# A graph network on one core: the degree factor moves into the first gather pass, and three VectorE passes beside the list placement are cut into seven pieces

## What was changed

The factor `dis` of a node's own row is applied by ScalarE when it empties a bank of the first gather pass (eight activations of 128x64 in place of one copy of 128x512). The norm in the placement drops its multiplication by `dis`, adds `x` in the first step of the unit instead of the second, and the three two-operand passes (add, subtract the mean, multiply by the reciprocal deviation) become seven instructions of 128x256 each. The two reductions stay whole.

```diff
+        pieces = [slice(n * QUAD, (n + 1) * QUAD) for n in range(UQ)]
...
                     if c >= 1:
                         dve.wait_ge(s_c, c)
-                    nc.vector.tensor_tensor(value[:, :, :], got_a[h][:, :, :],
-                                            bc(K["dis"][:, c * CH:(c + 1) * CH].unsqueeze(2), [P, CH, D]), ALU.mult
-                                            ).then_inc(s_v, 1)
-                if n == 1:
-                    dve.wait_ge(s_v, c + 1)
-                    nc.vector.tensor_tensor(value[:, :, :], value[:, :, :], got_x[h][:, :, :], ALU.add
-                                            ).then_inc(s_value, 1)
+                    for p in pieces:
+                        op = nc.vector.tensor_tensor(value[:, p, :], got_a[h][:, p, :], got_x[h][:, p, :], ALU.add)
+                    op.then_inc(s_value, 1)
...
-                    nc.vector.tensor_tensor(cent[:, :, :], value[:, :, :], bc(mean[:, :].unsqueeze(2), [P, CH, D]),
-                                            ALU.subtract).then_inc(s_c, 1)
+                    for p in pieces:
+                        op = nc.vector.tensor_tensor(cent[:, p, :], value[:, p, :],
+                                                     bc(mean[:, p].unsqueeze(2), [P, QUAD, D]), ALU.subtract)
+                    op.then_inc(s_c, 1)
...
-                    nc.vector.tensor_tensor(result[h][:, :, :], cent[:, :, :],
-                                            bc(rstd[:, :].unsqueeze(2), [P, CH, D]), ALU.mult).then_inc(s_done, 1)
+                    for p in pieces:
+                        op = nc.vector.tensor_tensor(result[h][:, p, :], cent[:, p, :],
+                                                     bc(rstd[:, p].unsqueeze(2), [P, QUAD, D]), ALU.mult)
+                    op.then_inc(s_done, 1)
...
-        stair_pass(nc, "e0", K, orders["S"], 0, y0, agg0, fresh=listing["S"], sort=sorts["D"], extra=ews, turned=keyrows)
+        stair_pass(nc, "e0", K, orders["S"], 0, y0, agg0, fresh=listing["S"], sort=sorts["D"], extra=ews, turned=keyrows,
+                   scale=K["dis"])
```

More of the change, by code:

```diff
@@ L1581, in place_and_relate @@
         s_store = [sem(f"store{r}") for r in range(3)]
-        s_v = sem("v")
         s_value = sem("value")
```

## The computation

```python
deg = segment_sum(ones, row, n)                      # row = src
dis = where(deg > 0, rsqrt(maximum(deg, 1.0)), 0.0)
msgs = x[col] * (dis[row] * dis[col])[:, None]       # col = dst
x1 = _layernorm(x + segment_sum(msgs, row, n))
# second layer: eight products of every row, one per relation
xw = einsum('ni,rih->rnh', x1, W)
out = segment_sum(xw[rel, src], dst, n)
```

## The kernel as it stood

| what | value |
|---|---|
| time, median of 3 (lowest to highest) | 6462.18 us (6434.98 to 6465.13) |
| profiled execution: its time, its span | 6439.94 us, 6437.8 us |
| busy: TensorE, VectorE, ScalarE, GpSimd | 3857.7, 2174.0, 1414.1, 2886.5 us |
| first gather pass: first bank emptied, last bank emptied | 1035.3 us, 1640.1 us |
| placement: list writes begin, from first to last | 1670.7 to 2303.6 us |
| placement: relation stores are issued, from first to last | 1700.6 to 2313.9 us |
| the list is loaded by the next pass | 2320.3 us |
| GpSimd's waits for targets, 1700 to 2400 us | 56.9 us in 6 waits |

### Profiler output for the unedited kernel

One profiled execution on the slowest core, in us unless ns is written; L12 is line 12 of the kernel. 1 busy time (PEld: TensorE's weight loads), 2 busy tenths in 40 slices (PEclk: granted clock), 3 DMA queues, 4 the chain that ended last, 5 costly groups with the idle time before them and its releaser, 6 DMA issues. The chain is left out here.

```text
span 6437.8 us, 74122 instructions
## 1 busy us (share of the span) xinstructions
PE 3857.7 (60%) x19983; PEld 3057.1 (47%) x19983; DVE 2174.0 (34%) x4653; ACT 1414.1 (22%) x3080; POOL 2886.5 (45%) x2799
## 2 busy tenths in 40 slices
PE   3333451667657742665266659888961668626698
PEld 2122111567423322665256636776741668426686
DVE  7444690324646620125301102333530112101134
ACT  0000000001334420011001126444520223302235
POOL 2555407664567766661555540000136660366602
PEclk8555575555667765555555569999975555755569
DMA  3000131111445641223534336554431222412235
GB/s 99 2 2 2 41 118 34 42 43 41 164 171 216 233 143 38 69 73 126 198 98 106 97 117 209 180 178 150 173 114 33 65 71 88 149 35 69 69 105 179
DMA packets 350926, 666.44 MB, mean 104 GB/s; under 512 B 182888, under 2 KB 184805, under 8 KB 335097
## 3 DMA queue, kind: packets, MB, share of 16 engines
q1 hardware_dynamic: 144349, 466.03, 20.6%
q10 hardware_dynamic: 118428, 130.12, 6.0%
q0 software_dynamic: 87808, 66.01, 5.0%
HBM read 338.02 MB, written 336.74 MB: 105 GB/s over the span
## 5 line engine op out<-in xcount | busy, mean ns | idle before, releaser
L1058 PE MATMUL e_ring<-e_msgs,e_hot 128*128 x6272 | 1419.6, 414 | 1068.6 <-issue 1053.9
L1058 PEld LDWEIGHTS e_ring<-e_msgs,e_hot 128*128 128x128 f32 x6272 | 1384.0, 328 | 1106.7 <-issue 1105.2
L925 POOL DMA_INDIRECT e_msgs<-y,index_D x784 | 740.2, 944 | 623.8 <-POOLq L77 243.8
L977 DVE TENSOR_TENSOR e_hot<-e_nodes,keys_D 128x2048 f32<-128x2048 f32 x147 | 336.9, 2292 | 1595.3 <-remote 867.8
L599 POOL DMA_INDIRECT list_D<-d_place,d_target x392 | 457.9, 1168 | 306.6 <-DVEq L553 187.6
L925 POOL DMA_INDIRECT e_msgs<-y,index_S x392 | 400.5, 1022 | 382.9 <-DVE index_S L963 199.4
L599 POOL DMA_INDIRECT list_S<-s_place,s_target x392 | 390.2, 995 | 363.2 <-DVEq L553 247.7
L1241 POOL DMA_INDIRECT m_far<-x,index_S x392 | 388.5, 991 | 356.0 <-DMA pairs_by_edge<-m_far 235.0
L1410 PE MATMUL m_ring<-m_region,m_hot 128*128 x1568 | 375.3, 425 | 223.8 <-issue 223.6
L1410 PEld LDWEIGHTS m_ring<-m_region,m_hot 128*128 128x128 f32 x1568 | 347.5, 328 | 252.2 <-issue 251.1
L925 POOL DMA_INDIRECT e_msgs<-x_by_relation,index_D x392 | 373.0, 952 | 207.6 <-issue 112.8
(11 more groups left out here) (365 smaller groups left out, 5818.8 us busy)
## 6 DMA issues: line engine op xcount, KB each, us to landing
x_by_relation<-d_stage SPq DMA_DIRECT2D x98, 1024.0 KB
agg<-e_stage ACTq DMA_DIRECT2D x196, 256.0 KB
n_in<-agg SPq DMA_DIRECT2D x42, 896.0 KB, 4.5
x<-n_out SPq DMA_DIRECT2D x28, 896.0 KB, 3.6
m_keyrow<-keys_by_step SPq DMA_DIRECT2D x49, 512.0 KB
m_region<-pairs_by_edge SPq DMA_DIRECT2D x49, 512.0 KB
messages<-m_region SPq DMA_DIRECT2D x98, 256.0 KB
m_region<-messages SPq DMA_DIRECT2D x49, 512.0 KB, 3.9
```

What stands on the lines that cost most here:

```text
L925: pool.indirect_dma_start(out=msgs[:, (i % HELD) * D:(i % HELD + 1) * D], out_offset=None, in_=source, in_offset=bass.IndirectOffsetOnAxis ...
L977: nc.vector.tensor_tensor(hot[g % 2][:, :, :], bc(nodes[:, 0:P].unsqueeze(1), [P, GS, P]), bc(order["keys"][:, g * GS:(g + 1) * GS].unsque ...
L1058: mm = nc.tensor.matmul(ring[:, bass.ds(bucket, D)], hot[g % 2][:, k, :], msgs[:, bass.ds(tile, D)], start=False, stop=False, skip_group_c ...
```

## On the chip

The edit cost 1.7% of the run time.

The changed kernel took 6560.15 us (median of 10 runs) beside 6455.25 us for the kernel before: a ratio of 1.0166, 95% interval 1.0142 to 1.019. It is slower by about 105 us, outside the range of the prediction.

The account below looks back on a forecast made before the run. The prediction let the end move by what DVE gains in the placement: 6462 us, less 10 there, plus 2 for the gather pass, about 6454 us. It predicted 6450 us, range 6410 to 6485.

Parts of the forecast that it names:

- GpSimd gains: List placement: of 78 us by which DVE passes stretch list writes, some 50 us were expected to vanish from GpSimd.
- GpSimd would only wait longer, and nothing else would change: List placement: GpSimd already waits for DVE's targets in about half of the units, so its gain would only lengthen waits.
- stalls without a visible releaser: Stretches in which all engines stall with no visible releaser; said to possibly move the time more, no size given.
- The end moves by what VectorE gains, 10 us: List placement: each of 14 chunks loses a 2.02 us pass, pieces give some back; 0.7 us a chunk, 10 us.
- The gather pass costs 2 us: First gather pass: scaled copies add 2.05 us a bank on ScalarE, but only the last bank shows, 2 us later.
- Slower by the ring of four banks: Gather pass: each bank's 2.05 us holds TensorE, adding 100 us, about 6550 us; chance of slower 0.12.

## Afterwards

### Why the prediction was wrong

**The main cause.** The changed kernel lost about 105 us (ratio 1.0166) because the list placement got slower by 117.6 us, 673.9 to 791.5: VectorE's whole 128x1792 passes no longer break up GpSimd's list writes. A row of 28 writes, one every 1.27 us, now runs nearly unbroken for some 36 us, and while it runs the engines that wait for TensorE learn late that its matmuls are done, by up to 25.6 us. Take as a lag the time from the end of TensorE's transposes of a step (a seventh of a chunk) to the start of ScalarE's copy of them: the lags of over 2 us add up to 394.4 us in place of 284.8. Four runs on another chip bear this out, with ratios to the kernel before on that chip. With the three passes whole again and all else as changed the ratio was 1.0011 (0.9995 to 1.0028). With the pieces kept and GpSimd made to wait after every seventh list write it was 1.0004 (0.9985 to 1.0024), and the lags were down to 92.2 us. With the cutting alone, in the kernel before, it was 1.0131 (1.01 to 1.0162), with lags of 393.8 us. With the list held back until the products were done, one lag of 2.2 us was left.

That list writes and pieces together make the loss is shown by these runs. That the whole passes help by stretching single writes is inferred: with them stretching came back (58.0 us), and in the kernel before four lags of 6.2 to 7.6 us ended 2.0 to 2.1 us after the start of a list write of 2.7 to 2.8 us. Long lags weren't new: the longest of all, 42.3 us, stands in the kernel before, but over 10 us there were 12 of them, and 18 after the change.

- **GpSimd gains.** Right. List writes take 0.97 us undisturbed, and some 50 us of what they took beyond that (their stretching) were to vanish; 77.7 us became 12.2, and a list write's mean went from 1168 to 1001 ns. The cause of the stretching was read rightly too: a write of 2.75 us began at 2082.16 us in the kernel before, 0.11 us after this pass of VectorE, which reads two tiles in SBUF:

```profile
2082.05 2.02 DVE L1667 TENSOR_TENSOR d_value<-d_got_a,dis 128x1792 f32<-128x1792 f32 x1 [0.32 <-DVEq L552]
```

The Trainium skill, "SBUF — State Buffer", section "Who interferes with whom", has it that such an instruction contends with a GpSimd instruction that reads SBUF. The trace agrees: a write beside a whole pass took 2.75 us, and 0.97 us alone.
- **GpSimd would only wait longer, and nothing else would change.** This is the step that failed. That nothing reads the list before the stage is over was true of the data. But the prediction took the engines as coupled by data and semaphores alone, and so counted a faster GpSimd as free. It wasn't: with the list held back until the products were done, the relation stores went out within 422.5 us, with the list beside them within 709.7 in the changed kernel (707.4 on the same chip, with the cutting alone in the kernel before). This coupling doesn't show as a dependency. It stood in the waits of the kernel before, for TensorE's results, as releases without a visible origin: 321.0 us over four lines (103.8, 98.5, 63.5 and 55.2, overlapping). The prediction passed over it as stalls without a visible releaser, and its sum put the effect of GpSimd's faster writes at nothing, where the stage grew by 117.6 us.
- **The end moves by what VectorE gains, 10 us.** The size was right: one pass fewer per chunk, and a pass in pieces takes 2.44 us against 2.02, as forecast (0.4 us more), so VectorE's busy time fell by 10.1 us. That the end would follow it was wrong: beside 117.6 us more in the stage nothing of it can be seen.
- **The gather pass costs 2 us.** ScalarE's eight scaled copies of a bank were to show for the last bank alone. They cost nothing that can be seen: the placement's first load of `agg0` comes at 1645.7 us after 1646.4, with 392 activations of 330 ns in place of 49 copies. The idle time was misread, though it didn't matter: in the kernel before ScalarE idled over 10 us ahead of 20 of the 49 copies, not of most; the median was 6.5 us, still above the 2.05 us that a bank's scaled copies add.
- **Slower by the ring of four banks.** The prediction's one way to a slower kernel was that every bank's 2.05 us hold up TensorE at its ring of four PSUM banks, 100 us in all, which gives about 6550 us. That lies near the measured 6560.15 by luck: the mechanism didn't occur, as the gather pass ended no later.

### What to carry to other kernels

Before making an engine off the critical path faster, look at what the others do while it is busy: compare their waits inside and outside its rows of work, even where no dependency joins them. A wait put down to nothing visible, on several engines at once and over when a burst ends, is a coupling to be tested; two small edits tested it here, holding the burst back altogether and putting pauses into it. When TensorE's consumers wait, compare when TensorE started its next instructions: if it went on, as here, look for a late signal before a slow engine.

### What the runs showed of the hardware that was not expected

- A row of indirect list writes from GpSimd delays what other engines learn from TensorE. In one stretch of the changed kernel, transposes that TensorE started at 2109.78 us (0.44 us long) were copied by ScalarE at 2130.51. Signals of ScalarE to TensorE stayed prompt there: TensorE's next transposes began at 2130.94 us, 0.06 us after that copy (0.37 us long) had ended. The Trainium skill, "Perfetto Trace Analysis", section "Tensor Engine Instruction (MATMUL, LD_WEIGHTS)", places the push of a matmul's semaphore after PSUM's acknowledgement of its writes, later than the end that a profile estimates. The lags fit a delay behind the estimated end. The trace has the semaphore's update at 2130.49 us, 0.02 us before the copy, so the time passed ahead of that update; whether the acknowledgement or the push of the update was held up, no run here shows.
- What in the row does it also stays open. The pauses ended GpSimd's issuing and let the writes in flight land, so the two weren't told apart.
- The wait for a list write's landing after every seventh took 3.3 us on average (181.3 us in 55 waits), 6.8 at most: so short a break, after some 9 us of writes, went with lags of 92.2 us, where the changed kernel had 394.4.
